# Local attention of a two-stage transformer block: PE's small products put side by side, exponentials read from PSUM with the norm as scale and bias

**Profiler page.** The page is one execution under the profiler, slowest core; times in us unless marked ns, Lnnn a source line. Parts: engine busy times, 40 slices in busy tenths (PEclk is TensorE's granted clock), DMA queues, the critical chain, the costliest instruction groups (busy, mean ns, idle before and its releaser), DMA issues.

```text
span 1173.3 us, 32195 instructions
## 1 busy us (share of the span) xinstructions
PE 1087.3 (93%) x10744; PEld 944.4 (80%) x10744; DVE 917.6 (78%) x2180; ACT 783.4 (67%) x2247; POOL 729.8 (62%) x920
## 2 busy tenths in 40 slices
PE   6899999999999999977999999979879999999797
PEld 6799999999999999965877777758657777777586
DVE  4677788777777777667888888868578888888596
ACT  2788888888888888845666666633246666666432
POOL 4655555555555555338888888811278888888134
PEclk9999999999999999998999999999989999999999
DMA  9400000000010000001111111010011111110001
GB/s 201 103 2 1 2 0 0 0 0 0 0 42 0 0 0 1 2 17 30 29 29 28 28 28 28 22 39 5 20 30 29 28 27 27 27 27 22 6 18 54
DMA packets 75055, 27.99 MB, mean 24 GB/s; under 512 B 56883, under 2 KB 72925, under 8 KB 74846
## 3 DMA queue, kind: packets, MB, share of 16 engines
q1 hardware_dynamic: 73244, 26.53, 9.7%
q10 hardware_dynamic: 1730, 0.43, 0.3%
HBM read 12.30 MB, written 2.10 MB: 12 GB/s over the span
## 4 chain that ended last, share of the span: by engine, by line
PE 74%; ACT 9%; DVE 9%; issue 5%; POOL 1%; ACTq 1%; DVEq 0%; POOLq 0%
PE bank L580 9%; PE bank L476 7%; PE bank L503 6%; PE bank L458 6%; PE bank L627 6%; PE bank L663 5%; PE bank L492 5%; PE bank L610 5%; PE bank L587 5%; ACT Pr L772 4%; PE bank L595 4%; PE bank L603 3%; PE bank L569 3%; PE bank L467 3%; PE bank L678 2%
## 5 line engine op out<-in xcount | busy, mean ns | idle before, releaser
L1336 POOL TENSOR_TENSOR Pr<-Pr,rc 128x512 f32<-128x512 f32 x128 | 133.2, 1040 | 147.1 <-DVE rc L964 147.1
L772 ACT ACTIVATE Pr<-bank,mx 128x128 f32<-128x128 f32 x512 | 180.5, 369 | 9.8 <-DVE mx L960 9.6
L476 PE MATMUL bank<-KT,QP 128*128 128x128 f32 x1024 | 135.2, 275 | 0.4 <-ACT Pr L772 0.4
L476 PEld LDWEIGHTS bank<-KT,QP 128*128 128x128 f32 x1024 | 125.6, 191 | 0.9 <-ACT Pr L772 0.6
L755 ACT ACTIVATE QP<-bank 128x512 f32<-128x512 f32 x128 | 76.6, 599 | 64.5 <-PE bank L458 64.3
L825 ACT ACTIVATE Pf<-Pf 128x512 f32<-128x512 f32 x64 | 40.4, 632 | 116.7 <-DVE Pf L1120 116.7
L1012 DVE TENSOR_TENSOR PTl<-bank,PTh 128x512 fp32r<-128x512 f32 x128 | 88.5, 691 | 37.9 <-ACT PTh L760 37.4
L772 ACT ACTIVATION_READ_ACCUMULATOR Pr<-bank,mx 128x1 f32 x512 | 106.9, 209 | 0.0
L580 PE MATMUL bank<-Whl,hTh 128*128 128x512 f32 x256 | 90.5, 435 | 13.5 <-DVE hTl L1149 13.5
L1360 POOL TENSOR_TENSOR XC<-XC 128x512 f32<-128x512 f32 x64 | 81.0, 1279 | 31.1 <-DVE XC L1108 30.4
L989 DVE TENSOR_TENSOR Yl<-bank,Yh 128x512 fp32r<-128x512 f32 x128 | 87.1, 680 | 1.0 <-ACT Yh L780 1.0
(11 more groups left out here) (183 smaller groups left out, 3580.8 us busy)
## 6 DMA issues: line engine op xcount, KB each, us to landing
VX<-V SPq DMA_DIRECT2D x128, 64.0 KB, 2.2
yc<-XC SPq DMA_DIRECT2D x64, 32.0 KB
yc<-XC SPq DMA_DIRECT2D x128, 15.8 KB
XC<-in_ctx SPq DMA_DIRECT2D x1, 1664.0 KB, 22.7
XC<-in_x SPq DMA_DIRECT2D x1, 1664.0 KB, 25.1
out<-XC SPq DMA_DIRECT2D x3, 512.0 KB, 3.2
QP<-in_L_xattn_Wkv SPq DMA_DIRECT2D x1, 1024.0 KB, 7.7
XC<-in_L_ffn_wqkv SPq DMA_DIRECT2D x2, 512.0 KB, 3.6
```

Source lines behind the costliest of these rows:

```text
L476: nc.tensor.matmul(bank[S_BANK[u % 2]][:, i * P:(i + 1) * P], QP[:, hh, b4, 2 * i:2 * i + 2, :], KT[:, 2 * sp2 + b4 // 2, b4 % 2, :], star ...
L772: last = act.activation(Pr[:, u4, i, :], sv[:, i, :], ACT.Exp, bias=mx[:, u4, i:i + 1], accum_out=sm[:, u4, i:i + 1])
L1336: pool.tensor_tensor(Pr[:, b4, :, :], Pr[:, b4, :, :], rc[:, b4, :, None].to_broadcast([P, 4, KEYS]), ALU.mult).then_inc(s_pn, 1)
```

**Timings so far.**

| | us |
|---|---|
| time, median of 3 | 1179.57 |
| profiled execution, its own time | 1175.7 |
| its span | 1173.3 |
| first attention phase, mean TensorE clock granted | 1.00 of full speed |
| busy in 50 us of attention (910 to 960 us): PE | 48.57 |
| PEld | 39.72 |
| DVE | 43.99 |
| ACT | 33.48 |
| POOL | 43.32 |

**Reference program.**

```python
h = shift_token(x)                       # half of the channels from the token before
q, k, v = split(h @ wqkv, 3)             # 8 heads of 64
q = l2norm(q) * qs;  k = l2norm(k) * ksc # norm over the 64 channels of a head
q, k = rotary_xpos(q, k)
sim = einsum('bhwid,bhwjd->bhwij', q * 8.0, k_blocks)
sim = where(mask, -max, sim)             # causal in a window of 64
o = softmax(sim) @ v_blocks
x = x + o @ wo
# then the MLP: x = x + (a * gelu(g)) @ w2 + b2
```

**Change tried.** On PE the two groups of 64x64 products (scores, values with probabilities) now follow each other, and the transposes of q and k stand at the end of the step. The dummy product is gone and a semaphore increment stands in its place. The q and the k projection have separate semaphores and stand apart. The transposes of the probabilities and the products with the values belong to tile t-4, the output projection to t-5, so the pipeline has one more step. DVE no longer subtracts: it takes the negative maximum and multiplies it by the inverse norm of q (128x8). ACT takes the exponential directly from the PSUM bank in 8 instructions of 64 columns, one for each head, with the norm as scale and the product as bias. POOL scales only k, and the factor 8 is folded into the tables. The orders on ACT, DVE and POOL are changed to fit.

```diff
...
-    for t in range(n - 4, n + 4):
+    for t in range(n - 4, n + 5):
...
+        fb = sb("fb", [P, 2, 4, 2])
...
         s_vx = [sem(f"values_other_half{i}") for i in range(4)]
...
             def att_tile(need, t, s4):
...
+                def projection(bk, slot, col, sem):
+                    for k, (l, r) in enumerate(((hTh, Wh), (hTh, Wl), (hTl, Wh))):
+                        last = nc.tensor.matmul(bank[bk][:, :], l[:, slot, :], r[:, col:col + 512],
+                                                start=(k == 0), stop=(k == 2))
+                    last.then_inc(sem, 1)
+                if valid(t, pairs):
+                    need(A["hl"], t + 1)
+                    need(A["rot"], t)
+                    need(A["sqd"], t)
+                    projection(0, p, 0, A["qd"])
+                if valid(t - 5, pairs):
+                    j = t - 5
+                    need(A["ote"], j + 1)
+                    for c in range(4):
+                        last = nc.tensor.matmul(bank[7][:, 0:DIM], OTf[:, c, :], Wo[:, c, :],
+                                                start=(c == 0), stop=(c == 3))
+                    last.then_inc(A["wo"], 1)
+                if valid(t - 1, pairs):
+                    j = t - 1
+                    need(A["hl"], j + 1)
+                    need(A["ote"], j - 3)
+                    projection(2, q, 2 * INNER, A["v"])
+                if valid(t, pairs):
+                    need(A["rotk"], t)
+                    need(A["sqk"], t)
+                    projection(1, p, INNER, A["qk"])
+                if valid(t - 4, pairs):
+                    j = t - 4
+                    need(A["pn"], j + 1)
+                    need(A["res"], j)
+                    for c in range(4):
+                        last = nc.tensor.transpose(bank[7][:, c * P:(c + 1) * P], Pf[:, p, c, :, :], ident[:, :])
+                    last.then_inc(A["pt"], 1)
                 if valid(t - 2, pairs):
                     j = t - 2
                     need(A["fe"], j + 1)
...
+                    need(A["e"], j)
                     for e in range(2):
...
                         nc.tensor.matmul(bank[5 + e][:, 0:256].rearrange("p (c k) -> p c k", c=4), identb[:, :],
                                          causal[:, None, :].to_broadcast([P, 4, SEQ]),
                                          start=True, stop=False, skip_group_check=True)
+                if valid(t + 1, pairs):
+                    need(s_yc[q], 24 * (t + 1 - q) + 48, 24)
+                    need(A["fe"], t - 1)
+                    nc.tensor.transpose(bank[4][:, 0:P], yc[:, q, :], ident[:, :]).then_inc(A["h"], 1)
+                if valid(t - 2, pairs):
                     for c in range(4):
                         for e in range(2):
                             for b in range(2):
...
                                     FT[r, c, 64 * b:64 * b + 64], FT[r, 4 + c, 64 * b:64 * b + 64],
                                     start=False, stop=(c == 3), skip_group_check=True)
                     last.then_inc(A["s"], 1)
...
+                    j, sj = t - 4, s4
                     need(A["pte"], j + 1)
                     need(s_vx[sj], 8 * (j - sj) + 32, 8)
...
-                    nc.tensor.matmul(bank[2][:, 0:8], identb[:, :], identb[:, 0:8], start=True, stop=True)
...
+                    need(A["ve"], min(j + 4, pairs) if isinstance(j, int) else j + 4)
+                    pe.sem_inc(A["av"], 1)
                     for c in range(4):
                         for b in range(2):
                             for e in range(2):
...
                                     bank[2][r, c * P + 64 * b:c * P + 64 * b + 64],
                                     v, PTf[r, c, 64 * b:64 * b + 64], start=True, stop=True)
                     last.then_inc(A["o"], 1)
...
+                if valid(t - 1, pairs):
+                    j = t - 1
+                    need(A["sc"], j + 1)
+                    need(A["hl"], min(j + 3, pairs) if isinstance(j, int) else j + 3)
+                    for c in range(8):
+                        last = nc.tensor.transpose(bank[3 + c // 4][:, (c % 4) * P:(c % 4 + 1) * P],
+                                                   qr[q][:, c // 4, 2 * (c % 4):2 * (c % 4) + 2, :], ident[:, :])
+                    last.then_inc(A["f"], 1)
...
                 if valid(t - 2, pairs):
                     j = t - 2
...
-                    act.activation(Pf[:, p, :, :, :], Pf[:, p, :, :, :], ACT.Exp, scale=F_SCALE).then_inc(A["e"], 1)
+                    need(A["f"], j + 1)
+                    need(A["s"], j)
+                    act.activation(FT[:, :, :], banks[:, 3:5, :].rearrange("p a n -> p (a n)"),
+                                   ACT.Copy).then_inc(A["fe"], 1)
+                if valid(t - 1, pairs):
+                    j = t - 1
+                    need(A["cl"], j + 1)
+                    need(A["y0"], j)
+                    act.activation(rl[:, :], ss[:, q, :], ACT.Ln, scale=NEWTON_SCALE).then_inc(A["ln"], 1)
+                    need(A["ln"], j + 1)
+                    need(A["sc"], j - 1)
+                    act.activation(rn[:, q, :], rl[:, :], ACT.Exp, scale=-0.5).then_inc(A["y0"], 1)
+                    need(A["v"], j + 1)
+                    need(A["o"], j - 3)
+                    act.activation(V[:, (s4 - 1) % 4, :, :], bank[2][:, :], ACT.Copy).then_inc(A["ve"], 1)
+                if valid(t - 4, pairs):
+                    j = t - 4
+                    need(A["pt"], j + 1)
+                    need(A["o"], j)
+                    act.activation(PTf[:, :, :], bank[7][:, :], ACT.Copy).then_inc(A["pte"], 1)
+                if valid(t + 1, pairs):
+                    need(A["h"], t + 2)
+                    need(A["v"], t)
+                    act.activation(hTh[:, q, :], bank[4][:, 0:P], ACT.Copy).then_inc(A["he"], 1)
...
+                    need(A["rot"], t + 1)
                     need(A["ssd"], t)
                     act.activation(sq[:, 0:8, :], bank[0][:, :], ACT.Square).then_inc(A["sqd"], 1)
                     need(A["rotk"], t + 1)
                     act.activation(sq[:, 8:16, :], bank[1][:, :], ACT.Square).then_inc(A["sqk"], 1)
...
+                if valid(t - 4, pairs):
+                    j = t - 4
                     need(A["o"], j + 1)
                     need(A["wo"], j)
                     act.activation(OTf[:, :, :], bank[2][:, :], ACT.Copy).then_inc(A["ote"], 1)
+                if valid(t - 2, pairs):
+                    j = t - 2
+                    need(A["bi"], j + 1)
+                    need(A["pt"], j - 1)
+                    for e in range(2):
+                        for c in range(4):
+                            last = act.activation(Pf[:, p, c, e, :], bank[5 + e][:, c * SEQ:(c + 1) * SEQ], ACT.Exp,
+                                                  bias=fb[:, p, c, e:e + 1], scale=rn[:, p, 2 * c + e:2 * c + e + 1])
+                    last.then_inc(A["e"], 1)
...
                         att_need(A["res"], GROUP)
                         att_need(A["rot"], pairs)
+                        att_need(A["sqd"], pairs)
...
             def att_tile(need, t, s4):
...
+                if valid(t - 4, pairs):
+                    j = t - 4
+                    need(A["su"], j + 1)
+                    dve.reciprocal(fr[:, p, :, :], fs[:, p, :, :]).then_inc(A["r"], 1)
+                if valid(t - 1, pairs):
+                    j = t - 1
+                    need(A["sqk"], j + 1)
+                    need(A["sc"], j - 1)
+                    dve.tensor_reduce(ssc[:, q, :, 0], sq[:, :, :], AX.X, ALU.add).then_inc(A["ssd"], 1)
+                if valid(t - 5, pairs):
+                    j = t - 5
+                    need(A["wo"], j + 1)
+                    y = Y[:, bass.ds(t - 5, 1), :].rearrange("p o d -> p (o d)")
+                    dve.tensor_tensor(y, bank[7][:, 0:DIM], y, ALU.add).then_inc(A["res"], 1)
+                if valid(t - 1, pairs):
+                    j = t - 1
+                    need(A["ssd"], j + 1)
+                    dve.tensor_reduce(ss[:, q, :], ssc[:, q, :, :], AX.X, ALU.max).then_inc(A["cl"], 1)
+                if valid(t, pairs):
+                    need(A["qd"], t + 1)
+                    need(A["ad"], t - 1)
+                    rotated(0, p).then_inc(A["rot"], 1)
+                    need(A["qk"], t + 1)
+                    rotated(1, p).then_inc(A["rotk"], 1)
+                if valid(t + 1, pairs):
+                    need(A["he"], t + 2)
+                    dve.tensor_tensor(hTl[:, q, :], bank[4][:, 0:P], hTh[:, q, :].bitcast(fp32),
+                                      ALU.subtract).then_inc(A["hl"], 1)
                 if valid(t - 2, pairs):
                     j = t - 2
                     need(A["s"], j + 1)
...
+                    dve.tensor_reduce(fm[:, p, :, :].rearrange("p c e -> p e c"), sv, AX.X, ALU.max,
+                                      negate=True).then_inc(A["m"], 1)
```

(35 more changed lines are left out.)

**Effect.** The edit saved 0.66% of the run time.

The kernel after the change takes 1170.48 us, the median of 12 runs (1167.8 to 1176.15), beside 1180.05 us of the kernel before, timed with it: a ratio of 0.9934, 95% interval 0.9907 to 0.996. Run again later it came to 0.9945 (0.9922 to 0.9969). The forecast was 1162 us, a ratio of 0.985. The kernel did get faster, by 5 to 10 us and not by 18.

What follows compares the result with a forecast made beforehand. PE was taken to set the pace of the attention phases. A shorter PE step was to save 19 to 22 us over 64 steps, the extra pipeline step to give back about 4 us, for 1162 us, range 1148 to 1183.

Steps and rivals of the forecast that it cites:

- The saving of a step: PE's attention step falls by 0.3 to 0.35 us from 7.03, to about 6.7; over 64 steps 19 to 22 us less.
- The cost of the exponentials: On ACT, eight exponentials of 64 columns take about 1.9 us; ACT rises from about 4.7 to about 6.0 us a step.
- What draining gives back: Filling and draining of the attention pipeline: the extra pipeline step, twice, gives back about 4 us of the saving.
- The way to the other side: Exponentials cost 369 ns each, eight 2.95 us; ACT needs over 7.1 us a step and bounds, about 1190 us; slower 0.14.

**Why the prediction was half right.**

The kernel after the change ran at 0.9934 of the one before (0.9907 to 0.996), 1170.48 against 1180.05 us. The forecast was 1162 us from a base of 1179.57. The main cause of the shortfall is the drain of the attention pipeline at the end of each layer. The forecast gave it 4 us back; filling and draining together gave back about 14. A second cost, a stall in every other step of DVE's small product, is as large, but a misread step of the kernel before hid it in the sum. With either of the two removed alone the kernel took 1154.76 and 1156.65 us, less than the forecast; no run removed both.

**The saving of a step.** The prediction took 0.3 to 0.35 us less for each of 64 steps, 19 to 22 us. The mean step fell from 7.22 to 6.91 us, 0.31 us. The number was right by luck, as two errors of about 0.2 us cancel. First, the prediction read the step of the kernel before as 7.03 us, 0.19 too low; three steps in four are 7.04 to 7.11 us, but every fourth was 7.4 to 7.8. The chain of waits before shows where, at the first step of each turn of the loop over four steps:

```profile
609.29 0.26 PE bank L634
609.55 0.34 issue
609.89 0.39 PE bank L562 x2
...
615.59 0.18 issue
```

With the new order these long steps are gone. With the new order and the old softmax the steps in the middle of a phase are 7.03 to 7.07 us, and there PE waits for POOL's scaling, so no run shows what PE's new order saves by itself. Second, the new step was forecast at about 6.7 us and is 6.91: it has a stall that the prediction did not see.

**The small product on DVE.** This is the product of 8 columns that makes the bias. The prediction gave it no price. It takes 0.17 us alone, but 1.18 to 1.30 us in every second step, where it reads two operands from SBUF while POOL adds. The exponentials then begin half a microsecond late, and PE waits 0.2 us in such a step for a copy that ACT makes behind them. With the maxima kept in PSUM, and nothing else changed, it took 0.17 us every time, the mean step was 6.62 us, and the kernel took 1154.76 us (0.9823 of the kernel before). It was that short beside POOL's additions too. So the new order with the new softmax is worth 0.60 us a step, and the stall took 0.29 of it back, 14 to 16 us of the kernel's time. The Trainium skill, page "SBUF — State Buffer", section "SBUF: two separate sides", states this rule: a DVE operation with two SBUF inputs and a GpSimd operation that reads SBUF share a pair of ports under an exclusive lock, and the later one blocks to the end of the other's instruction. The trace agrees: the product that began at 1003.20 us, beside POOL's two additions from 1003.13 to 1005.65, ended at 1004.43, and the first addition at 1004.41.

**The cost of the exponentials.** The prediction worked out about 1.9 us for eight of 64 columns, from operations without a scale and a bias read from memory. They take 2.47 us, 0.29 us from start to start and 419 ns each. ACT went from 33.5 to 46.1 us of 50; the forecast was about 45. In the steady steps this does no harm: with the stall gone, ACT was busy 48.2 of 50 us and the step still fell to 6.62. The Trainium skill, page "ScalarE: Activation LUTs", section "What ACT_TABLE_LOAD costs", gives 186 ns plus 0.833 ns a column, 93 ns more for each pointer operand and an overlap of 93 ns. That gives an estimate of 425 ns for each exponential and 332 ns from one to the next. The trace agrees on the first (419 ns) and not on the second: it has 289 ns from start to start, and the measured value decides.

**What draining gives back.** This is the step that failed. The prediction said "about 4 us", for one more step of the pipeline twice; 14 us were given back, and two copies on ACT moved forward bring them back with the extra step still in. At 0.31 us a step, a phase of 31 steps should have got 9.5 us shorter. In the kernel after, profiled again, the two phases got 0.5 and 4.6 us shorter. So 14 of 19 us were lost. The reason is the order on ACT. At the end of the attention the MLP already starts: ACT makes two copies that PE needs for the MLP's first two products. They stand behind the exponentials of the step before, and those are now 2.47 us long, at the end of the list. PE, which works in order, waited 5.5 us for the two copies, against 2.1 before, with its own attention work behind that wait. It was busy only 1.59 us of the 5 from 755 to 760 us, the clock fell to 0.50 (1.2 GHz) there and stayed so beyond 780 us. In a second profile of the same kernel it fell some 4 us earlier, ahead of the longer of the two waits, and stood at 0.50 from 755 to 770 us. In the second layer, with the same waits, it fell for only some microseconds. At half clock an output projection took 2.09 us and not 1.17, the first MLP products 6.73 us and not 4.46.

With the two copies moved ahead of the exponentials and nothing else changed, the wait in the first drain was 0.4 us, the clock stayed up through that drain (in the second it fell to 0.68 for one window of 5 us), the two phases were 10.4 and 9.0 us shorter than before, and the kernel took 1156.65 us (0.9833, 0.9776 to 0.989). That is the whole gain of the steps, with the extra step of the pipeline still in. So the ends cost nothing net once the copies stand ahead. The drains were still longer than before (36.9 and 37.4 us against 30.8) and the filling shorter; what the extra step costs by itself no run separates. With the copies left where they are and products that nobody reads put into PE's pauses, the clock stayed at 1.00 in both drains, the phases were 5.9 us shorter together than after, and the kernel took 1164.19 us (0.9883). So about 6 of the 14 us are the clock, and about 8 the waits themselves. The share of the clock is less certain: how long it stayed at half differed between two profiles of the same kernel.

**Which half of the change paid.** The new order with the old softmax took 1164.4 us (0.9884, 0.983 to 0.9937), its step 7.05 us and its drains shorter by 4 to 7 us than those of the full change. The new softmax in the old order took 1268.34 us (1.0756), since exponentials in front of ACT's copies closed a ring of waits of 8.44 us. As it was built, the new softmax probably did not pay for itself; the intervals of the order alone (up to 0.9937) and of the whole change (0.9907 to 0.996) overlap. What it brings in the steps (7.05 to 6.91 us) it lost in the drains. Its worth shows only with the stall removed (6.62 us).

**The way to the other side** was that exponentials of 369 ns, taken from the cross-attention, would need 2.95 us in a step and make ACT the bound, at 1190 us. Each took even longer, 419 ns, but they overlap, and 2.47 us left room.

What stays open: why the first step in a turn of the old loop was 0.4 to 0.7 us longer, and why the new order hides it. No run separated the branch from what follows it.

**What to carry to other kernels.**

When work on an in-order engine gets longer, look at what stands behind it at the ends of the pipeline as well as in a steady step. There the next stage's first pieces wait in the same line, and PE waits for them. Check each small DVE operation with two operands in SBUF against what POOL does at that time; one of 8 columns cost about 15 us here, and moving one operand to PSUM removed it. Take the step of a software pipeline as a mean over whole turns of its loop, and take the price of an operation from a row with the same kind of scale and bias.

**What the runs showed of the hardware that was not expected.**

- An operation of 128x8 on DVE with both operands in SBUF took 0.17 us alone and up to 1.30 us beside POOL's additions; it ended 0.02 us after POOL's instruction. With one operand in PSUM it took 0.166 to 0.168 us in all 64 cases.
- An exponential of 128x64 from PSUM with scale and bias from SBUF took 419 ns, more than one of 128x128 in the same kernel with its own bias (369 ns); eight in a row took 2.47 us.
- The granted clock fell to 0.50 in the first drain after PE had been busy about 3.3 us in each of two windows of 5 us (745 to 755 us) and 1.59 us in the next. In one profile it fell inside a wait of 3.4 us and stood at 0.50 beyond 780 us; in another of the same kernel it fell before that wait began and stood so from 755 to 770 us. In the second layer, with the same waits, no window of 5 us was under 0.66.
